# Ending the three attention stages of a four-layer gated cross-attention model: order of the last tile's steps, of the weight splits and of the last transposes

## The diff under test

It does these things.

- In the first step of a drain (`last_max`: there is a tile i-1 but no tile i) TensorE does the output projection of tile i-3 last instead of ahead of the transposed maxima, and VectorE adds it after the normalisation of tile i-2.
- GpSimd's two early weight splits of a feed-forward block go from the hooks k = -2, -1 to k = 0, 1.
- The transpose of tile 6 goes to a PSUM bank of its own in `mha(0)` (bank 1) and in the last attention (5, with tile 7 in 3); tiles 6 and 7 there wait for one copy fewer, and the matmuls of zeros ahead of them stay only for tile 5.
- The first router's product of tile t is issued one step later, the last two after the pipeline.
- In the choosing router ScalarE does both SiLUs of its hidden layer behind the pipeline, ahead of the second half of the split of x and of the first expert SiLU; TensorE puts one of two early up-projections behind the second router product; VectorE moves the second half of the split and two products into the gaps of the router's chain.
- In the fourth attention 9 and 6 matmuls of zeros ahead of the transposed probabilities become 1 and 2.

```diff
--- before.py
+++ after.py
@@ -447,7 +447,7 @@
         def xT_bank(m, t):
 
 
-            return bank[5 if m == 3 and t >= 5 else 3]
+            return bank[(1, 3, 3, 5)[m] if t == 6 else 3]
 
         def normed_tile(m, t, g):
 
@@ -831,20 +831,23 @@
 
                 def tile_step(i):
                     now, one, two, three, six = (tiles_of(calls, lag, i) for lag in (0, 1, 2, 3, 6))
+                    last_max = one and not now
                     if now:
                         scores(*now)
-                    if three:
+                    if three and not last_max:
                         projected_out(*three)
                     if one:
                         max_transposed(*one)
                     if six:
                         m, t, g = six
                         n = NEXT_LN[m]
-                        if t > 4:
+                        if t == 5:
                             keep_warm(0 if now else WARM_T[m], 6)
+                        if m == 0 and t == 6:
+                            pe.wait_ge(raw_ready, 2 * NT)
                         pe.wait_ge(xn_ready, NT * n + t + 1)
                         pe.wait_ge(exp_done, min(i - 1, NT * (calls[-1] + 1)))
-                        after(pe, xT_ready, NT * n + t)
+                        after(pe, xT_ready, NT * n + t - (t >= 6 and m in (0, 3)))
                         nc.tensor.transpose(xT_bank(m, t)[:, 256:256 + P], normed_tile(m, t, g), ident).then_inc(xT_psum, 1)
                     if two and not one:
                         keep_warm(3, 0)
@@ -855,6 +858,8 @@
                             pe.wait_ge(xT_ready, NT * NEXT_LN[six[0]] + six[1] + 1)
                         pe.wait_ge(maxT_ready, one[2] + 1)
                         shifted_scores(*one)
+                    if three and last_max:
+                        projected_out(*three)
                 pipeline(calls, tile_step, while_draining, opening)
 
             def router(i, w, tiles):
@@ -885,10 +890,11 @@
             def early_router(i, m):
 
                 def hook(k):
-                    if k >= 0:
-                        keep_warm(1 if k else 0, 6)
-                        pe.wait_ge(xT_ready, NT * NEXT_LN[m] + 4 + k)
-                        router(i, gate_w[:, i, :], range(4) if k == 0 else (3 + k,))
+                    if k == 1:
+                        keep_warm(1, 6)
+                    elif k >= 0:
+                        pe.wait_ge(xT_ready, NT * NEXT_LN[m] + 4 + max(k - 1, 0))
+                        router(i, gate_w[:, i, :], range(4) if k == 0 else (2 + k,))
                 return hook
 
             def first_drain(k):
@@ -944,10 +950,10 @@
                     last = mm(o[:, :], hi, xT_lo[:, ts], start=False)
                 last.then_inc(up_psum, 1)
 
-            def early_ups(f, state):
-
-                for j, (k, c) in enumerate(pair_order(f, 0)[:EARLY_UPS[f]]):
-                    up(f, state, 0, j, k, c)
+            def early_ups(f, state, which):
+
+                for j in which:
+                    up(f, state, 0, j, *pair_order(f, 0)[j])
 
             def tile_sums(f, t, p2=None):
 
@@ -1161,8 +1167,9 @@
                         project(w, xT, half)
 
             mha(0, while_draining=first_drain, opening=rest_of_opening)
-            pe.wait_ge(xT_ready, NT * 2)
-            router(0, gate_w[:, 0, :], (NT - 1,))
+            for t in (NT - 2, NT - 1):
+                pe.wait_ge(xT_ready, NT + t + 1)
+                router(0, gate_w[:, 0, :], (t,))
 
             def values_and_weights(n):
                 if n == 0:
@@ -1226,13 +1233,13 @@
             pe.wait_ge(e1_added, 8 * (NT - 1))
             mha(2, 3, while_draining=last_drain)
             router_hidden(1)
-            early_ups(1, states[1])
-
+            early_ups(1, states[1], range(1))
             for half in range(2):
                 pe.wait_ge(r1_ready, half + 1)
                 for t in range(4 * half, 4 * half + 4):
                     last = mm(bank[6][:, 256 + t * 16:256 + (t + 1) * 16], r1[:, t * P:(t + 1) * P], rw2[:, :])
             last.then_inc(r2_psum, 1)
+            early_ups(1, states[1], range(1, 2))
 
             pe.wait_ge(r2_ready, 1)
             nc.tensor.transpose(bank[7][:, 0:P], r2[:, :, :], ident).then_inc(r2T_psum, 1)
@@ -1264,7 +1271,7 @@
                         if i == 3:
                             last.then_inc(s3_psum, 1)
             for g in range(2):
-                keep_warm(9 - 3 * g, 3 - g)
+                keep_warm(1 + g, 3 - g)
                 pe.wait_ge(p3_ready, g + 1)
                 for k in range(2):
                     last = nc.tensor.transpose(bank[2 + g][:, k * P:(k + 1) * P], p3[:, 4 * g + 2 * k:4 * g + 2 * k + 2, :], ident)
@@ -1432,8 +1439,6 @@
                         split_up(f, 0, k + 3)
                     if k == 0:
                         split_x(f, 0)
-                    if k == 3 and f == 1:
-                        router_hidden(0)
                 return hook
 
             def router_hidden(half):
@@ -1546,9 +1551,10 @@
                 self_values(g)
             combT_halves(1, (6, 3))
             mha(2, 3, while_draining=early_splits(1))
+            router_hidden(0)
+            router_hidden(1)
+            silu(1, states[1], 0, 0)
             split_x(1, 1)
-            silu(1, states[1], 0, 0)
-            router_hidden(1)
             silu(1, states[1], 0, 1)
             router_2()
 
@@ -1761,8 +1767,8 @@
 
             def early_splits(f):
                 def hook(k):
-                    if k in (-2, -1):
-                        split_up(f, k + 2, k + 3)
+                    if k in (0, 1):
+                        split_up(f, k, k + 1)
                 return hook
 
             def ffn(f):
@@ -1905,8 +1911,14 @@
                     ins.then_inc(xn_ready, 1)
 
             def mha(*calls, while_draining=None, opening=None):
+                def projection_added(m, t, g):
+                    dve.wait_ge(y_psum, g + 1)
+                    dve.wait_ge(x_biased, g + 1)
+                    v.tensor_tensor(x_tok[:, t, :], x_tok[:, t, :], bank[7][:, 0:D], ALU.add).then_inc(x_added, 1)
+
                 def tile_step(i):
-                    now, two, three = (tiles_of(calls, lag, i) for lag in (0, 2, 3))
+                    now, one, two, three = (tiles_of(calls, lag, i) for lag in (0, 1, 2, 3))
+                    last_max = one and not now
                     if now:
                         m, t, g = now
                         dst = row_max[:, g % 2, :].rearrange("p (c s) -> p c s", c=QUAD)
@@ -1922,17 +1934,16 @@
                             .then_inc(max_ready, 1)
                         if m == 2 and t == 0:
                             add_biases(1)
-                    if three:
-                        m, t, g = three
-                        dve.wait_ge(y_psum, g + 1)
-                        dve.wait_ge(x_biased, g + 1)
-                        v.tensor_tensor(x_tok[:, t, :], x_tok[:, t, :], bank[7][:, 0:D], ALU.add).then_inc(x_added, 1)
+                    if three and not last_max:
+                        projection_added(*three)
                     if two:
                         m, t, g = two
                         dve.wait_ge(pv_done, 4 * g + 4)
                         v.reciprocal(inv_sum[:, :], bank[6][:, P:2 * P]).then_inc(inv_ready, 1)
                         dve.wait_ge(inv_ready, g + 1)
                         v.tensor_tensor(oT[:, g % 2, :], bank[6][:, 0:P], inv_sum[:, :], ALU.mult).then_inc(on_ready, 1)
+                    if three and last_max:
+                        projection_added(*three)
                 pipeline(calls, tile_step, while_draining, opening)
                 if calls[-1] != 1:
                     dve.wait_ge(xn_ready, NT * (NEXT_LN[calls[-1]] + 1))
@@ -2271,6 +2282,7 @@
                 dve.wait_ge(r2_psum, 1)
                 v.tensor_copy(r2[:, :, :], bank[6][:, 256:256 + NT * 16].rearrange("p (t e) -> p e t", t=NT))\
                     .then_inc(r2_ready, 1)
+                product(1, states[1], 0, 0)
                 dve.wait_ge(r2T_psum, 1)
                 src = bank[7][:, 0:P].rearrange("p (f s) -> p f s", f=2)
 
@@ -2278,6 +2290,8 @@
                     return ap.unsqueeze(2).broadcast_to([P, 2, S])
                 link(v.reduce_max(rcol[:, :], src, AX))
                 v.tensor_tensor(rwork[:, :, :], src, over_tokens(rcol[:, :]), ALU.subtract).then_inc(dve_to_act, 1)
+                split_x(1, 1)
+                product(1, states[1], 0, 1)
                 dve.wait_ge(act_to_dve, 4)
                 link(v.reduce_sum(rcol[:, :], rp[:, :, :], AX))
                 link(v.reciprocal(rcol[:, :], rcol[:, :]))
@@ -2301,9 +2315,6 @@
                 link(v.reciprocal(rcol[:, :], rcol[:, :]))
                 link(v.tensor_scalar(rcol[:, :], rcol[:, :], gates[:, 6:7], None, ALU.mult))
                 v.tensor_tensor(rsel[:, :, :], rp[:, :, :], over_tokens(rcol[:, :]), ALU.mult).then_inc(rsel_ready, 1)
```

(3 more changed lines are left out.)

## The computation

```python
x = x + tanh(g_xattn[0]) * attention_0(layernorm(x), ctx, mask)      # 16 heads, rotary
x = x + tanh(g_ffn[0])   * moe_0(layernorm(x))       # 8 experts, top 2 per token, silu(gate) * up
x = x + tanh(g_xattn[1]) * attention_1(layernorm(x), ctx, mask)
x = x + tanh(g_ffn[1])   * (self_attention(layernorm(x)) + moe_1(layernorm(x)))   # top 2 of 8 linear experts
x = x + tanh(g_xattn[2]) * windowed_attention(layernorm(x), ctx)
# 16 experts, each picks its 32 tokens of 256:
#   probs = softmax over tokens of (silu(h @ router_w1) @ router_w2); top 32; silu(h @ w1) * (h @ w2) @ w3
x = x + tanh(g_ffn[2])   * moe_2(layernorm(x))
x = x + tanh(g_xattn[3]) * (softmax(layernorm(x) @ ctx.T / sqrt(128)) @ ctx)
x = x + tanh(g_ffn[3])   * moe_3(layernorm(x))       # 8 experts, top 2
```

## Baseline

| | us |
|---|---|
| median of 3 runs (lowest to highest) | 487.26 (486.11 to 487.61) |
| time of the profiled execution | 485.9 |
| its span | 484.1 |
| TensorE matmuls busy | 452.3 (93%) |
| VectorE busy | 325.9 (67%) |
| ScalarE busy | 229.3 (47%) |
| GpSimd busy | 164.4 (34%) |
| chain that ended last: TensorE, VectorE, issue, ScalarE, GpSimd | 78%, 6%, 6%, 4%, 4% |

### One profiled run, no edit

The page is one execution under the profiler, slowest core; times in us unless marked ns, Lnnn a source line. Parts: engine busy times, 40 slices in busy tenths (PEclk is TensorE's granted clock), DMA queues, the critical chain, the costliest instruction groups (busy, mean ns, idle before and its releaser), DMA issues.

```text
span 484.1 us, 14470 instructions
## 1 busy us (share of the span) xinstructions
PE 452.3 (93%) x5945; PEld 339.5 (70%) x5960; DVE 325.9 (67%) x754; ACT 229.3 (47%) x531; POOL 164.4 (34%) x263
## 2 busy tenths in 40 slices
PE   8899889999998899999868999999999898999996
PEld 3567656884676456777636787878777556889885
DVE  5887556764675799888836855545543568688785
ACT  1425653313357341667775424444443447556651
POOL 4446521253373321888640212112220320121191
PEclk9999999999999999999999999999999999999999
DMA  8990006331000000000000211222112202124211
GB/s 280 339 189 6 25 1 202 122 126 44 3 5 3 1 1 1 4 5 3 24 24 0 70 42 51 61 66 62 52 47 68 66 2 80 34 76 152 98 57 55
DMA packets 29474, 30.82 MB, mean 64 GB/s; under 512 B 2256, under 2 KB 25312, under 8 KB 29408
## 3 DMA queue, kind: packets, MB, share of 16 engines
q1 hardware_dynamic: 28240, 28.22, 19.6%
q10 hardware_dynamic: 1168, 1.66, 1.2%
HBM read 29.29 MB, written 0.59 MB: 62 GB/s over the span
## 4 chain that ended last, share of the span: by engine, by line
PE 78%; DVE 6%; issue 6%; ACT 4%; POOL 4%; DMA 0%; ACTq 0%; POOLq 0%; DVEq 0%
PE psum L624 75%; POOL rstd_slot L1747 1%; PE psum L768 1%; PE psum L1101 1%; DVE x_norm L1903 1%; POOL shift_slot L1749 1%; POOL x_tok L1732 1%; DVE hid L2023 1%; POOL w_up_lo L1759 1%; ACT act_out L1467 1%; PE psum L638 1%; PE psum L848 0%; ACT act_out L1447 0%; POOL var_slot L1744 0%; DVE x_tok L2104 0%
## 5 line engine op out<-in xcount | busy, mean ns | idle before, releaser
L1759 POOL TENSOR_TENSOR w_up_lo<-w_up,w_up_hi 128x512 fp32r<-128x512 f32 (+1 forms) x32 | 38.6, 1207 | 202.0 <-ACT w_up_hi L1421 130.2
L624 PEld LDWEIGHTS psum<-w_dn,hid 128*32 128x32 f32 (+1 forms) x1344 | 79.4, 137 | 11.3 <-issue 6.1
L624 PE MATMUL psum<-w_dn,hid 128*32 128x128 f32 (+1 forms) x1344 | 84.6, 275 | 2.0 <-DVE hid L2045 0.7
L624 PE MATMUL psum<-xT_hi,w_up_lo 128*128 128x512 f32 x136 | 59.4, 437 | 4.4 <-DVE hid L2023 2.9
L1915 DVE TENSOR_REDUCE raw_max<-psum 128x8 f32<-128x512 f32 x64 | 41.2, 686 | 21.2 <-PE psum L624 21.1
L624 PE MATMUL psum<-xT_lo,w_up_hi 128*128 128x512 f32 x136 | 53.5, 393 | 0.0
L624 PE MATMUL psum<-xT_hi,w_up_hi 128*128 128x512 f32 x136 | 53.4, 392 | 0.0
L1398 ACT ACTIVATE probsT<-psum 128x1024 f32<-128x1024 f32 x32 | 32.8, 1024 | 42.3 <-PE psum L624 42.3
L2175 DVE TENSOR_TENSOR hid<-act_out,psum 128x512 f32<-128x512 f32 x28 | 19.2, 687 | 37.2 <-ACT act_out L1569 37.1
L1689 POOL TENSOR_TENSOR k_blk<-kT,const 128x512 f32<-128x512 f32 x24 | 25.3, 1057 | 47.6 <-PE psum L624 39.6
L624 PE MATMUL psum<-zero_bf 128*128 128x512 bf16 x137 | 37.1, 406 | 2.0 <-POOL zero_bf L1655 0.9
(11 more groups left out here) (238 smaller groups left out, 941.4 us busy)
## 6 DMA issues: line engine op xcount, KB each, us to landing
comb_row<-combine SPq DMA_DIRECT2D x17, 512.0 KB, 4.0
v_blk<-in_value_zeros SPq DMA_DIRECT2D x2, 2048.0 KB, 18.1
w_up<-in_L_ffn_w SPq DMA_DIRECT2D x32, 128.0 KB, 2.3
w_dn<-in_L_ffn_w SPq DMA_DIRECT2D x16, 128.0 KB, 2.1
w_up<-in_L_ffn_mlp_w SPq DMA_DIRECT2D x8, 256.0 KB, 2.6
hid<-in_ctx SPq DMA_DIRECT2D x2, 512.0 KB, 16.0
w_up<-in_L_ffn_gate_up_proj SPq DMA_DIRECT2D x8, 128.0 KB, 2.4
w_dn<-in_L_ffn_mlp_w SPq DMA_DIRECT2D x8, 128.0 KB, 2.1
```

Source lines behind the costliest of these rows:

```text
L624: return nc.tensor.matmul(o, l, r, start=start, stop=stop)
L1759: pool.tensor_tensor(w_up_lo[:, slot, 0:m], w_up[:, slot, 0:m], w_up_hi[:, slot, 0:m].bitcast(F32), ALU.subtract).then_inc(w_lo_ready[f], 1)
```

## Timing with the edit

Faster: a run takes 0.65% less time than it did.

The changed kernel takes 485.25 us (median of 20 runs, 482.83 to 491.46), the kernel before took 487.95 us beside it (20 runs, 485.94 to 492.55). The ratio is 0.9935 (95% interval 0.9912 to 0.9958), so the change saves 3.2 us (2.0 to 4.3). The ratio leaves out slow runs, those more than 1.5% above the fastest of the same kernel (two of the changed kernel's 20); the medians of all runs differ by 2.7 us. The profiled execution took 482.92 us with a span of 481.1 us.

A forecast was written before the change was run, and what follows sets the result against it. TensorE was taken to set the pace over most of the span, but chains of short steps over four engines in the drains; 1.5 + 1.4 + 0.5 - 0.2 = 3.2 us, so 487.26 becomes 484.0 us, range 481.9 to 485.9.

The forecast's parts named there:

- First drain: End of the first attention: last tile's copy at about 64.0 instead of 65.50, with tile 6 in its own bank: 1.5 us.
- Last drain and choosing router: Copy of tile 7 1.3 us earlier without the table load ahead; router's exponential at about 259.5 instead of 260.94: 1.4 us.
- Fourth attention: Zeros hold the transposes 1.91 us, but VectorE waited only 0.71 us and is itself the limit beyond that: 0.5 us.
- Last maxima forward and splits later: Drains: maxima give nothing, the projection behind them may add 0.1 us in each of two; splits fill idle GpSimd: -0.2 us.
- The way to the other side: Fewer zeros let the clock fall after a gap, giving back more than 3.2 us: 489 us; slower by over 0.3%: 0.06.

## Looking back

### Why the prediction came out where it did, and where its terms did not

The main cause of the measured gain (3.2 us, ratio 0.9935, interval 0.9912 to 0.9958) is that three short waits were taken off the chain at the ends of attention stages: 1.50 us in the first drain (last softmax exponential to first up-projection of the feed-forward block behind), 0.88 us at the last drain and the choosing router (last exponential to the router's result), 0.88 us in the fourth attention (second group of transposes to the next first up-projection). The first and the third were shown in the traces by putting their parts back alone, and the second as far as the copy of the last tile; its full length is read from the traces with an undisturbed clock. The total was forecast at 3.2 us, 1.5 + 1.4 + 0.5 - 0.2, but that the two agree so closely is partly luck: three of the four terms were off, in both directions. (487.26 less 3.2 is 484.1, not the 484.0 that was forecast; measured were 485.25, beside 487.95 for the kernel before.)

- **First drain, forecast 1.5 us, measured 1.50.** The reading was that the last three tiles took turns at one bank, each behind the copy of the one before, a router product and zeros. Before, the last tile was copied out 1.93 us after it was normalised, after the change 0.42 us. With the old transposes put back alone the stretch from the last exponential to the first up-projection went from 9.33 to 10.83 us, and the kernel from 3.2 to 1.6 us faster than before. Bank, zeros and router products went back together; four of the zeros alone, put back beside the separate bank, left the stretch at 9.33 us, so with a bank of its own for tile 6 those zeros cost nothing.

- **Last drain and choosing router, forecast 1.4 us, measured 0.88: the term was too large.** That the table load of 1.28 us held the last copy was right: the copy came 1.54 us earlier, and with the old router order it went back from 8.57 to 10.11 us behind the last exponential (that kernel was no faster than before, ratio 0.9996, but two falls of the clock in the stretch had part in it). What failed was the step from the copy to the router's exponential, said to come 1.4 us earlier with no working given; it came 0.87 us earlier. The forecast did name what holds it, the second expert SiLU and the table load. Its input came 2.02 us earlier (15.35 us behind the last exponential instead of 17.37), but the exponential then waited 1.18 us for the load, where before it had waited for its input.

  The load came that late because of a row of steps that starts on TensorE. TensorE had a whole up-projection in its program ahead of the 16 small matmuls of the router, so all 16 ran behind both hidden SiLUs, 1.85 us from 253.59; then came the second up-projection (1.65 us), the expert SiLU (0.6 us) and the second table load (1.28 us), one behind the other. This row is read from the trace; no run changed one of its steps alone. Of the 0.88 us, 0.21 belong to the separate bank: with the old transposes put back the stretch is 25.36 us, against 25.15 changed and 26.03 before, all at a clock of 1.00. The other 0.67 us are left for the router's new order. On an engine that runs in program order, the input that is ready early buys nothing while the instruction ahead of it is long.

  The Trainium skill, "ScalarE: Activation LUTs", section "What ACT_TABLE_LOAD costs", gives about 1.28 us for the load and about as much again for a drain, 2.66 us for each switch. This trace agrees on the load and shows no such drain: the SiLU ends at 257.58, the load runs from 257.59, and the exponential starts at 258.88.

- **Fourth attention, forecast 0.5 us, measured 0.88: the term was too small.** The limit was read rightly, namely VectorE's wait of 0.71 us for TensorE, which went to nothing. The step that failed took 0.2 us off it, because VectorE was said to be the limit itself beyond the wait, without a row to support that. Once the wait was gone, the whole of it and the start-up of the next operation, 0.80 us at the reciprocal, moved forward with everything behind. With the zeros put back alone the wait was 0.72 us again, the stretch 16.24 us and the kernel 2.7 us faster than before (0.5 us less than the change, inside the intervals, so the trace carries this part).

- **Last maxima forward and splits later, forecast a loss of 0.2 us, measured nothing.** It was right that the maxima were not what the shifted scores waited for; they wait for ScalarE's copy of xT, by 0.28 us in the traces before and after. With both parts put back alone the drains were 9.32 and 25.14 us, against 9.33 and 25.15, and the ratio was 0.9938, that of the change. The 0.1 us for each delayed projection was not there in any of the three drains. The trace suggests why, though no run tried it alone: the projection put off ends about when the last exponential does (55.83 and 55.61 us), and the transpose behind it starts 1.13 us after that exponential has begun, against 1.12 us in the kernel before.

- **The way to the other side, a fall of the granted clock, priced at over 3.2 us without a row for the price.** It happens, but it is smaller than that and not tied to one place. In the changed kernel's first trace the clock was 0.50 (the 1.2 GHz level) from about 65 to 68.5 us, right behind the first drain, in which TensorE had waited up to 0.66 us at a time. There it cost about 0.4 us. In a second trace of the changed kernel it fell at 252 to 256 us and the router's stretch took 26.76 instead of 25.15 us, 1.6 us. The kernel before has such falls too: 34 of its 53 runs with a recorded clock were below 1.00. By "TensorE: Matmul & The Clock Gate" in the Trainium skill, section "Part 1: The HAM clock gate", the two states are 1.2 and 2.4 GHz; the traces agree, as start to start of the wide matmuls is 0.23 us at one level and 0.43 at the other. The runs don't show which gap brings the fall on: four matmuls of zeros put back into the first drain gave 2 runs at 1.00 of 12, against none of 11 without.

So of the 3.26 us that the stretches gave, the two traces show 3.0 at the end: 0.64 us came on top ahead of the first drain, in code that the change doesn't touch, and 0.95 us went in the first feed-forward block, 0.4 to the clock and the rest to a later landing of its last down-projection weights (a wait of 0.75 us against 0.18). Neither the 0.64 nor the wait goes with the change: the last exponential of the first drain stood at 54.59 in one trace of the changed kernel and at 55.77 in the other, and the wait was 0.76 us with the old first drain put back and absent in two kernels with the new one.

### What to carry to other kernels

At the end of a software pipeline, look at how long the last item lies between "ready" and "taken": 1.93 us here, of which 1.5 were a shared buffer and work of lower urgency issued in between (the runs don't part the two). When an instruction is moved up, follow the program of the next engine line by line, because what stands ahead of it there sets the gain (the copy had gained 1.54 us, the result gained 0.88). And a part that is expected to be worth under 0.5 us is read from the length of its own stretch, which repeated to 0.01 us between traces where the clock stayed at 1.00, while whole times of this kernel spread over 5 us and more.

### What the runs showed of the hardware that was not expected

- The mean granted clock of a whole run of this kernel was below 1.00 in 34 of 53 runs before, and in 59 of 61 with the new first drain. Runs of the kernel before at 1.00 had a median of 485.8 us, those at 0.996 of 487.2 to 487.5. (The new first drain is counted here without the kernel that kept four more matmuls of zeros in it.) A fall of 3 to 4 us cost 0.4 us behind the first drain, where the chain that ended last ran over VectorE before (from 66.30 us) and over TensorE with the fall (7.47 us from 63.68), and 1.6 us at the router, where it runs over TensorE either way (5.71 us from 251.24 without the fall, 7.35 us from 252.17 with it).
- VectorE's first 128x16 subtraction beside GpSimd's weight split took 1.18 us in the trace before and 0.17 us with the split elsewhere. It was off the chain: with the split put back it took 1.18 us again, and the stretch to the router's result was 25.14 us, against 25.15 without, so that this large saving on one instruction moved the end by nothing. First the kernel before, then the kernel after:

```profile
238.10 1.27 POOL L1759 TENSOR_TENSOR w_up_lo<-w_up,w_up_hi 128x512 fp32r<-128x512 f32 x1 [2.71 <-ACT w_up_hi L1421]
238.22 1.18 DVE L1921 TENSOR_TENSOR row_max<-raw_max,row_max 128x16 fp32r<-128x16 f32 x1
```

```profile
237.03 0.17 DVE L1933 TENSOR_TENSOR row_max<-raw_max,row_max 128x16 fp32r<-128x16 f32 x1
```
